# A routed expert layer: sorted rows kept as half-precision pairs, ten row buffers, pads written behind each expert's rows

## What was changed

Each token's row is stored as two float16 halves (high, low) in the same 130 words; the normalised float32 rows go to `y2`, which uses `x_sb`. The copy for the second choice is made by a DMA per batch. Pads are written only behind the last row of each expert (one 256-row write each, and one at the end). Ten row buffers stand in place of two; place and weight are read from them directly. The turned tile arrives as halves, and is copied whole out of its bank, by VectorE for even tiles and by ScalarE for odd ones. The turn is a product with a float16 identity. GpSimd computes the path mask of batch 3 and the low half of batch 0. The shared expert's first layer rotates over four banks, and VectorE casts every third of its high halves. Every load of sorted rows still waits for all scatters. The order on ScalarE, VectorE and TensorE between the sum and the shared expert changes as shown.

```diff
-CAPACITY = B * S
+CAPACITY = B * S + ET
 PAD_ROW = E * CAPACITY
-FILL_ROWS = 13
+POOL_PATH = B - 1
+ROW_HOMES = 10
...
         y = row_and_place[:, :, 0:H]
+        row_hi = row_and_place[:, :, 0:H // 2].bitcast(F16)
+        row_lo = row_and_place[:, :, H // 2:H].bitcast(F16)
+        y2 = x_sb
...
-        padding = x2[:].rearrange("p n d -> p (n d)")[:, 0:FILL_ROWS * (H + 2)]
+        padding = sb("padding", [P, PARTS, H + 2])
...
+        x_row, at = within(arena_f, B * S, (ROW_HOMES, PARTS * (H + 2)))
+        x_row = x_row.rearrange("p k (n d) -> p k n d", n=PARTS)
...
-        S_UP_BANKS = 0, 1
+        S_UP_BANKS = 0, 1, 6, 7
...
+        def cast_by_dve(n):
+            return n >= 3 and n % 3 == 0
...
+            def pad(first):
+                rows = sorted_dram.ap()[first, :].rearrange("(p n) d -> p n d", n=PARTS)
+                sp.dma_start(rows, padding[:]).then_inc(pads_out, 16)
+
+            sp.wait_ge(ffn_const_ready, 1)
+            pad(slice(PAD_ROW, PAD_ROW + ET))
+            for b in range(B):
+                if b:
+                    sp.wait_ge(row_lo_ready, b)
+                else:
+                    sp.wait_ge(row_lo_by_pool, 1)
+                sp.dma_start(row_and_place2[:, batch_tiles(b), 0:H], row_and_place[:, batch_tiles(b), 0:H]
+                             ).then_inc(second_in[b], 16)
+            sp.wait_ge(ends_ready, 1)
+            for e in range(E):
+                pad(bass.ds(sp.value_load(end_row[0:1, e:e + 1], min_val=0, max_val=PAD_ROW - ET), ET))
+
             sp.wait_ge(table_ready, 2)
+            sp.wait_ge(pads_out, 16 * (E + 1))
             sp.wait_ge(scattered, 16 * TOP * TILES)
-            for k in range(SLOTS):
-                load(k, k)
-            for j in range(SLOTS, EXPERT_TILES):
-                sp.wait_ge(xT_in_psum, j - SLOTS + 1)
-                sp.wait_ge(place_kept, j - SLOTS + 1)
-                load(j, j % SLOTS)
-                if j == SLOTS:
+            for j in range(EXPERT_TILES):
+                if j >= ROW_HOMES:
+                    done = j - ROW_HOMES
+                    sp.wait_ge(y_row_out[done % Y_SLOTS], 16 * PARTS * (done // Y_SLOTS + 1))
+                load(j, j % ROW_HOMES)
+                if j == ROW_HOMES:
                     sp.wait_ge(bias_cleared, 1)
-                if j < SLOTS + TILES:
-                    t = j - SLOTS
+                for t in range(max(0, 2 * (j - ROW_HOMES)), min(TILES, 2 * (j - ROW_HOMES + 1))):
                     sp.dma_start(bias_of_tile[t * E:(t + 1) * E, t * H:(t + 1) * H], down_b).then_inc(bias_in, 16)
...
+            pool.wait_ge(bounds_ready, 1)
+            pool.tensor_scalar(held[:, POOL_PATH], columns[0:SMALL], bounds[:, 0, POOL_PATH:POOL_PATH + 1],
+                               bounds[:, 1, POOL_PATH:POOL_PATH + 1], ALU.max, ALU.min).then_inc(pool_held, 1)
+            pool.wait_ge(pool_held, 1)
+            pool.tensor_tensor(held[:, POOL_PATH], held[:, POOL_PATH], columns[0:SMALL], ALU.subtract).then_inc(pool_held, 1)
+            pool.wait_ge(pool_held, 2)
+            pool.tensor_scalar(on_path[:, POOL_PATH], held[:, POOL_PATH], 0.0, None, ALU.is_equal).then_inc(path_by_pool, 1)
+            pool.iota(row_and_place2[:, :, H].bitcast(U32), pattern=[[P, TILES]], base=B * S, channel_multiplier=1
+                      ).then_inc(second_places, 1)
+            pool.wait_ge(row_hi_ready, 1)
+            pool.tensor_tensor(row_lo[:, batch_tiles(0)], y2[:, batch_tiles(0), :], row_hi[:, batch_tiles(0)], ALU.subtract
+                               ).then_inc(row_lo_by_pool, 1)
+            pool.wait_ge(second_places, 1)
+            pool.wait_ge(row_lo_by_pool, 1)
...
-                    if k:
-                        pool.wait_ge(second_rows, 1 + (t1 // TPB if i else B - 1))
                     for t in range(t0, t1):
+                        if k and t % TPB == 0:
+                            pool.wait_ge(second_in[t // TPB], 16)
+                        elif t and t % TPB == 0:
+                            pool.wait_ge(row_lo_ready, t // TPB)
...
-            def keep_place(j):
-                pool.wait_ge(x_row_in[j % SLOTS], 16 * (j // SLOTS + 1))
-                pool.tensor_copy(result_weight[:, j * PARTS:(j + 1) * PARTS], x_row[:, j % SLOTS, :, H + 1])
-                pool.tensor_copy(result_place[:, j * PARTS:(j + 1) * PARTS], x_row[:, j % SLOTS, :, H]
-                                 ).then_inc(place_kept, 1)
-
-            ahead = 2 * SLOTS
-            for j in range(ahead):
-                keep_place(j)
             for j in range(EXPERT_TILES):
-                if j + ahead < EXPERT_TILES:
-                    keep_place(j + ahead)
-                pool.wait_ge(place_kept, j + 1)
                 pool.wait_ge(y_row_ready, j + 1)
                 for n in range(PARTS):
-                    place_of = result_place[:, j * PARTS + n:j * PARTS + n + 1]
+                    place_of = x_row[:, j % ROW_HOMES, n, H:H + 1].bitcast(U32)
...
-            each = (PAD_ROW + ET) // P
-            pads = sorted_dram.ap().rearrange("(p j r) d -> p j (r d)", j=each // FILL_ROWS, r=FILL_ROWS)
             for n in range(2 * (E + 1) + 1):
-                if n == 2:
-                    act.wait_ge(ffn_const_ready, 1)
-                    act.dma_start(pads, padding.unsqueeze(1).to_broadcast([P, each // FILL_ROWS, FILL_ROWS * (H + 2)])
-                                  ).then_inc(zeroed, 16)
...
+            def high_rows(g):
+                act.wait_ge(y2_ready, TPB * (g + 1))
+                act.activation(row_hi[:, batch_tiles(g)], y2[:, batch_tiles(g), :], ACT.Copy).then_inc(row_hi_ready, 1)
...
             deviation(0)
             normalise(0)
             deviation(1)
+            turned_high(0)
+            high_rows(0)
+            deviation(2)
+            squash(0)
             normalise(1)
-            turned_high(0)
-            deviation(2)
             deviation(3)
-            squash(0)
+            turned_high(1)
             normalise(2)
-            turned_high(1)
             normalise(3)
             turned_high(2)
             turned_high(3)
+            high_rows(1)
             squash(1)
-            act.wait_ge(zeroed, 16)
+            high_rows(2)
+            high_rows(3)
...
+                    if not cast_by_dve(n):
+                        act.wait_ge(s_gelu_done, n + 1)
+                        act.activation(shared_hi[b][:, c, :], shared_g[:, n % 2, :], ACT.Copy).then_inc(s_hi_ready, 1)
...
-            def x_high(j, k):
+            def keep_turned(j, k):
                 act.wait_ge(xT_in_psum, j + 1)
-                act.activation(xT_hi[:, k, :], banks[XT_BANKS[k]][:, 0:ET], ACT.Copy).then_inc(xT_hi_ready, 1)
+                act.activation(xT[:, k, :], banks[XT_BANKS[k]][:], ACT.Copy).then_inc(xT_by_act, 1)
...
             turn_batch(0)
+            ask_gate(0)
             turn_batch(1)
-            ask_gate(0)
+            count_rows(0)
             turn_batch(2)
-            count_rows(0)
+            ask_gate(1)
             turn_batch(3)
-            for g in range(1, B):
-                ask_gate(g)
-            count_rows(1)
-            pe.wait_ge(x2_ready, B)
...
+                if n < 2:
+                    pe.wait_ge(x2_ready, n + 1)
+                elif n >= len(S_UP_BANKS):
+                    pe.wait_ge(s_gelu_done, n - len(S_UP_BANKS) + 1)
...
+                            if b == 0 and c == 1:
+                                count_rows(1)
...
-                pe.wait_ge(x_row_in[k], (j // SLOTS + 1) * 16)
-                for n in range(PARTS):
-                    mm = pe.transpose(banks[XT_BANKS[k]][:, n * P:(n + 1) * P], x_row[:, k, n, 0:H], ident[:])
+                home = j % ROW_HOMES
+                pe.wait_ge(x_row_in[home], (j // ROW_HOMES + 1) * 16)
+                for half in range(HALVES):
+                    for n in range(PARTS):
+                        mm = pe.matmul(banks[XT_BANKS[k]][:, half * ET + n * P:half * ET + (n + 1) * P],
+                                       x_row[:, home, n, half * H // 2:(half + 1) * H // 2].bitcast(F16), ident16[:],
+                                       start=True, stop=True)
...
+            def low_rows(g):
+                dve.wait_ge(row_hi_ready, g + 1)
+                dve.tensor_tensor(row_lo[:, batch_tiles(g)], y2[:, batch_tiles(g), :], row_hi[:, batch_tiles(g)],
+                                  ALU.subtract).then_inc(row_lo_ready, 1)
...
-            sum_stats(0)
-            hold(3)
+            first_stats(0)
+            rest_stats(0)
+            first_stats(1)
             spread(0)
-            trace(3)
-            sum_stats(1)
+            rest_stats(1)
+            first_stats(2)
             spread(1)
-            sum_stats(2)
-            sum_stats(3)
+            rest_stats(2)
             turned_low(0)
             spread(2)
-            spread(3)
+            first_stats(3)
             keep_logits(0).then_inc(logits_ready, 1)
```

(123 more changed lines are left out.)

73 lines of the change are left out of this document (37 added, 36 removed).

## The computation

```python
def _L0_xattn_ref(small, large):       # dynamic time warping of ctx against layernorm(x)
    D = _pairwise_euclidean(small, large)
    R = _dtw_cost(D)
    i_idx, j_idx, valid = _backtrack(R, T_small, T_large)
    return zeros.at[j_idx].add(small[i_idx] * valid)

def _L0_ffn_ref(x, gate_w, bias, up_w, up_b, down_w, down_b, sw_up, sb_up, sw_down, sb_down):
    scores = sigmoid(xf @ gate_w + bias)
    top_scores, top_idx = top_k(scores, 2)
    top_scores = top_scores / (sum(top_scores) + 1e-06)
    hact = gelu(einsum('th,ehi->tei', xf, up_w) + up_b)
    eo = einsum('tei,eih->teh', hact, down_w) + down_b
    combined = einsum('teh,te->th', eo * 0.1, w)
    shared = (gelu(xf @ sw_up + sb_up) @ sw_down + sb_down) * 0.1
    out = shared + combined
    return out / (max(abs(out), axis=-1) + 1e-06)

x = x + _L0_xattn_ref(ctx, _layernorm(x))
x = x + _L0_ffn_ref(_layernorm(x), ...)
```

## The kernel as it stood

| | |
|---|---|
| median of 3 runs | 278.06 us |
| the profiled execution, time / span | 277.87 us / 276.2 us |
| PE, DVE, ACT, POOL busy | 63%, 68%, 50%, 39% of the span |
| chain that ended last: DVE / POOL / issue / PE | 29% / 27% / 15% / 12% |
| chain: scatter to `sorted_dram` (L643) / to `expert_dram` (L664) | 11% / 14% |
| stretch 165 to 170 us: PE busy / 170 to 180 us | 4.56 us / 0.08 us |
| stretch 210 to 220 us: PE / DVE / ACT / POOL busy | 10.00 / 8.44 / 8.79 / 8.44 us |
| scatters of results (L664), every second one, start | 204.76, 207.63, 210.49 us |
| granted TensorE clock, 90 to 140 / 180 to 190 / 190 to 250 us | 0.50 / 0.65 / 1.00 |
| padding write: size, issue to landing | 8450 KB, 30.4 us |

### Its profile

One profiled execution on the slowest core, in us unless ns is written; L12 is line 12 of the kernel. 1 busy time (PEld: TensorE's weight loads), 2 busy tenths in 40 slices (PEclk: granted clock), 3 DMA queues, 4 the chain that ended last, 5 costly groups with the idle time before them and its releaser, 6 DMA issues.

```text
span 276.2 us, 5316 instructions
## 1 busy us (share of the span) xinstructions
PE 174.1 (63%) x1281; PEld 113.8 (41%) x1282; DVE 188.8 (68%) x931; ACT 139.4 (50%) x349; POOL 106.7 (39%) x203
## 2 busy tenths in 40 slices
PE   1592059713890001494377895089999999998691
PEld 0240023201230001382221332059999999996440
DVE  2852999999990671698895556047888888872044
ACT  5542038602630303239649981048888888882033
POOL 8400040000000002301577777324888888877000
PEclk9999558985898555555567999559999999999979
DMA  6002999999345000000011111122233232200545
GB/s 198 12 1 93 109 272 367 419 415 407 91 76 95 8 1 1 1 2 1 30 48 48 51 58 48 48 61 75 87 86 97 89 86 90 86 8 3 159 145 152
DMA packets 35522, 28.49 MB, mean 103 GB/s; under 512 B 15059, under 2 KB 31281, under 8 KB 35493
## 3 DMA queue, kind: packets, MB, share of 16 engines
q1 hardware_dynamic: 29190, 13.93, 21.0%
q10 hardware_dynamic: 3807, 9.98, 9.1%
q0 software_dynamic: 2496, 4.24, 4.7%
HBM read 12.57 MB, written 16.48 MB: 105 GB/s over the span
## 4 chain that ended last, share of the span: by engine, by line
DVE 29%; POOL 27%; issue 15%; PE 12%; DMA 9%; ACT 3%; DVEq 1%; ACTq 1%; SPq 1%; POOLq 0%
POOL expert_dram L664 14%; POOL sorted_dram L643 11%; DVE arena_b L1137 7%; DVE edge L1128 4%; DVE arena_f L1132 3%; PE bank L1074 3%; DVE arena_c L1129 3%; DVE arena_f L1139 2%; PE bank L882 2%; PE bank L880 2%; DMA arena_c<-expert_dram 2%; DVE stats L1083 1%; PE bank L916 1%; DMA choice_dram<-arena_f 1%; DMA ctx_sb<-in_ctx 1%
## 5 line engine op out<-in xcount | busy, mean ns | idle before, releaser
L664 POOL DMA_INDIRECT expert_dram<-arena_d,result_place x46 | 47.7, 1037 | 13.9 <-issue 12.2
L825 ACT ACTIVATE arena_f<-bank,tile_bias 128x256 f32<-128x256 f32 x92 | 36.3, 475 | 3.0 <-PE bank L983 2.5
L982 PE MATMUL bank<-arena_a,up_hi 128*128 128x256 f16 (+1 forms) x108 | 33.7, 312 | 0.0
L981 PE MATMUL bank<-down_hi,arena_d 128*128 x184 | 32.9, 219 | 1.0 <-DVE arena_g L1399 1.0
L1399 DVE TENSOR_TENSOR arena_g<-arena_f,arena_d 128x512 f16<-128x512 f32 x46 | 31.9, 694 | 1.6
L983 PE MATMUL bank<-down_hi,arena_g 128*128 x184 | 32.7, 219 | 0.0
L982 PE MATMUL bank<-down_lo,arena_d 128*128 x184 | 32.6, 219 | 0.0
L618 POOL COPY met_at<-arena_b 32x3 f16 (+1 forms) x26 | 3.9, 182 | 68.8 <-DVE arena_b L1197 64.6
L1137 DVE TENSOR_TENSOR_SCAN arena_b<-arena_c,edge,arena_a 64x33 f32<-64x33 f32 x92 | 25.6, 278 | 4.5 <-DMA arena_a<-dist_dram 4.5
L981 PE MATMUL bank<-arena_d,up_hi 128*128 128x256 f16 x92 | 26.2, 285 | 0.1
L983 PE MATMUL bank<-arena_d,up_lo 128*128 128x256 f16 x92 | 26.1, 284 | 0.0
(11 more groups left out here) (241 smaller groups left out, 464.0 us busy)
## 6 DMA issues: line engine op xcount, KB each, us to landing
sorted_dram<-x ACTq DMA_DIRECT2D x1, 8450.0 KB, 30.4
arena_g<-sorted_dram SPq DMA_DIRECT2D x23, 130.0 KB
arena_d<-in_L_ffn_up_w SPq DMA_DIRECT2D x6, 256.0 KB, 4.9
arena_d<-in_L_ffn_down_w SPq DMA_DIRECT2D x5, 256.0 KB, 4.9
x_sb<-in_x SPq DMA_DIRECT2D x4, 256.0 KB, 4.6
arena_b<-expert_dram SPq DMA_DIRECT2D x4, 256.0 KB, 5.1
arena_c<-expert_dram ACTq DMA_DIRECT2D x4, 256.0 KB, 6.0
out<-x_sb SPq DMA_DIRECT2D x4, 256.0 KB, 2.3
```

What stands on the lines that cost most here:

```text
L664: pool.indirect_dma_start(out=expert_dram.ap(), in_=y_row[:, j % Y_SLOTS, n, :], in_offset=None, out_offset=bass.IndirectOffsetOnAxis(ap=p ...
L825: last = act.activation(hid[:, k, m, cols], banks[UP_BANK + HALVES * k + m][:, cols], ACT.Gelu, bias=bias, scale=1.0 / WSCALE)
L981: pe.matmul(o, a_hi, b_hi, start=start, stop=False)
L982: pe.matmul(o, a_hi, b_lo, start=False, stop=False)
```

## On the chip

Change in run time: +0.47%.

The kernel after takes 277.24 us (median of 42 runs, 275.49 to 279.42), the kernel before 276.72 us (median of 42 runs beside it, 273.52 to 279.45). The ratio of the two, taken over all runs and not from the two medians, which are 0.5 us apart, is 1.0047, with a 95% interval of 1.0024 to 1.0070, so about 1.3 us more.

What follows compares the result with a forecast made beforehand. GpSimd's 32 scatters, then the expert loop on TensorE, set the end. Gains of 0.7 us (scatters) and 0.5 us (loop filling) sum to 1.2 us, as much again for row loads far ahead: 276.0 us, range 271.0 to 279.5.

Steps and rivals of the forecast that it cites:

- 0.7 us over the scatters of rows: From first routing to last sorted row: GpSimd's 32 scatters set the end; net win there about 0.7 us.
- while the expert loop fills: Start of the expert loop: one copy out of the turned tile, replacing cast and subtraction, wins about 0.5 us.
- row loads far ahead: Expert loop: loading sorted rows far ahead wins as much again as the other terms' 1.2 us.
- a late routing of batches 1 to 3 makes GpSimd wait: Second routing: slots ready at 143.5 us, GpSimd done with eight scatters at 142, so it waits.
- The row copy that GpSimd no longer makes there: Among GpSimd's scatters of rows: the only row copy on the path, 0.73 us, is taken off.
- the first scatter comes 1.3 us earlier: First batch's routing: high half no longer behind a second normalisation, so first scatter some 1.3 us earlier.
- nothing waited for the large padding write: Before the routing: the large padding write ran long before and nothing waited for it; removal given no gain.
- the pace: Expert loop: TensorE's order stays, four half products take the two float turns' 0.22 us; 2.86 us per tile for 23 tiles.
- The four banks for the shared expert: Shared expert: its four banks buy nothing, since its work ended at 170 us, before the scatters.

Runs made afterwards that it cites:

- the kernel with three placements undone: Kernel after with batch 3's mask on VectorE, low halves of batches 2 and 3 later, row count before shared expert's products; ratio 0.9917 to kernel before.

## Looking back

### Why the forecast of a small gain was wrong

The forecast was 276.0 us, a gain of about 2.1 us on the 278.06 us then known: 0.7 us over the scatters of rows, 0.5 us while the expert loop fills, and as much again, 1.2 us, for row loads far ahead (these add up to 2.4 us, a little more than the 2.1). Measured was a loss of 0.47% (0.24 to 0.70%), about 1.3 us. Four steps failed. VectorE's work beside the scatters was given no price and cost 2.42 us. The path mask on GpSimd was given no price and costs 1.24 us by itself in the kernel before, 0.43 us in the kernel after. The new order of routing was to bring the first scatter 1.3 us earlier and, with the mask back on VectorE, brought 0.31 us. The row loads far ahead brought nothing in the loop. In the other direction the large padding write was set at nothing, and leaving it out won 2.16 us in front. That 277.24 us lies only 1.2 us from 276.0 is luck: the kernel before runs at 276.72 us, not at 278.06, and these errors partly cancel.

**The main cause of the measured outcome is one GpSimd scatter held by VectorE.** The ninth scatter, the first of batches 1 to 3, took 3.39 us instead of 0.98, since the change put four 128x512 subtractions back to back on VectorE right behind the slots that release it; the next scatter came 3.70 us later instead of 1.28. GpSimd's scatters are one unbroken queue up to the loop, so this 2.42 us lies whole on the path up to the loop. With nothing but a wait behind each of the four subtractions the scatter took 1.38 us and the kernel 0.9989 (0.9952 to 1.0026) of the time before; the DMA copies of rows stood at the same place beside it. With the first two of them moved elsewhere it took 1.44 us, and the ratio was 0.9974 (0.9942 to 1.0007) instead of 1.0047. Forty scatters in the eight profiles that began under such a subtraction took longer than usual and ended 0.82 to 0.85 us after its end; held by one subtraction, a scatter lost up to 0.5 us. The one behind the four ended 0.84 us after the first break in VectorE's work, and so paid for the whole run. Behind two unbroken ones the scatter was let on after the first; why the longer run held it throughout is open, and so is which part of the chip is contended. The Trainium skill, GPSIMD Engine Reference, Key points, says that GpSimd shares its SBUF interfaces with VectorE and that instructions of VectorE with two SBUF inputs contend. The four subtractions have two SBUF inputs each, so the trace agrees. It agrees also in that subtractions of the same size with one input in PSUM held nothing: five scatters began 0.01 to 0.05 us behind the start of one and took 0.95 to 0.96 us, and the subtraction its usual 0.69. That a wait which leaves 0.04 us between them (142.84 + 0.67 to 143.55) is enough to let the scatter on is what the runs add.

**The step "a late routing of batches 1 to 3 makes GpSimd wait" was right, and it was sized fairly.** It named ScalarE's two further function loads and the count of rows behind two products of the shared expert. It put the wait at 1.5 us; GpSimd stood 1.21 us before the ninth scatter, of which 0.3 is the usual gap between two. In the kernel with the count of rows in front again, besides the mask on VectorE and the low halves later, that scatter began 0.87 us earlier after the first (10.43 instead of 11.30 us); the other two edits alone left it at 11.29 us each, so nearly the whole wait was the count's. The row copy that GpSimd no longer makes there was forecast at 0.73 us, and with the wait gone the stretch is 0.59 us shorter than in the kernel before (11.02 us), so that term was right too. What the forecast did not ask was what VectorE would be doing at the moment the slots came.

**The step "the first scatter comes 1.3 us earlier" failed twice.** It came 16.34 us after the path bounds, against 16.22 us before. First, the forecast gave no price to the path mask that went to GpSimd. Its three operations took 4.92 us, and VectorE's own masks beside them 0.79 and 1.33 us instead of 0.42:

```profile
114.83 2.21 POOL L660 TENSOR_SCALAR dist<-columns,bounds 77x512 f16<-77x512 f16 x1 [3.77 <-DVE bounds L1257]
...
115.20 0.79 DVE L1267 TENSOR_TENSOR dist<-dist,columns 77x512 bf16<-77x512 f16 x1
...
117.12 1.15 POOL L663 TENSOR_TENSOR dist<-dist,columns 77x512 f16<-77x512 f16 x1
117.22 1.33 DVE L1267 TENSOR_TENSOR dist<-dist,columns 77x512 bf16<-77x512 f16 x1
...
118.36 1.56 POOL L665 TENSOR_SCALAR dist<-dist 77x512 bf16<-77x512 f16 x1
```

These are the timelines of GpSimd and VectorE in the kernel after (start us, duration us, engine, line, operation). The mask alone, put into the kernel before, delayed its first scatter by 1.24 us. Second, the new order itself gave little. With the mask back on VectorE the first scatter came at 15.91 us after the bounds, only 0.31 us sooner than in the kernel before. The high half stands no more behind a second normalisation on ScalarE, as forecast, but TensorE turns the rows only when its 48 products of the sum are through: ScalarE had the rows ready earlier and then stood 1.02 us for the turned ones.

**The step "nothing waited for the large padding write" was wrong by 2.2 us, in the change's favour.** SyncE's issues stood while the write was in the DMA engines: single ones took up to 9.57 us, and the choices of the warping path, which are issued behind them, were read back from 80.22 us instead of 68.28. With the write put back alone the path bounds came at 117.18 us instead of 114.72, near the 116.88 of the kernel before. In the profiled stages this win covers most of the 2.8 us lost between the bounds and the tenth scatter. In the total it is less sure: with the write back the ratio rose by 0.3% only, within the intervals.

**Of the loop the pace was forecast right, the row loads far ahead were not.** GpSimd lost its small copies, yet 64.71 us stand against 64.65: TensorE set the pace and the four half products take the 0.22 us of the two float turns. The ten row buffers were forecast to win about 1.2 us, and with TensorE busy for 10.00 of 10 us in the loop already with two, there was nothing for them to win there. Filling the loop, from the last scatter of rows to the first of results, was forecast to gain 0.5 us and gained 0.70; whether by the single copy, as forecast, or by loads ahead no run separates. The four banks for the shared expert changed nothing on the path, as forecast: its work ended by 170 us in both kernels, and the last scatter of rows began after 174.

**What stays open.** The stages of the two profiled executions add up to -0.1 us, while 42 runs of each give a ratio that stands for +1.3 us and medians that differ by 0.5 us. The end of the kernel differs by 2 us between profiles that share its code (19.23 to 21.40 us behind the last scatter of results), which is more than the difference to be explained, so one pair of profiles can't close the sum. That the scatter's delay is the largest loss doesn't hang on this: by their ratios to the kernel before, the kernel with the waits was 0.6% faster than the kernel after (0.9952 to 1.0026 against 1.0024 to 1.0070, intervals that just touch), and the kernel with two subtractions moved 0.7% (0.9942 to 1.0007, clear of it). The 22 scatters behind the tenth took 28.5 to 30.0 us from kernel to kernel; the long ones among them begin under a subtraction of VectorE, but no run set out to move them.

### What to carry to other kernels

Before work is moved to VectorE, look at what GpSimd has to do at that moment: here four subtractions with two SBUF inputs each and no wait between them held one scatter for 2.4 us, about their own length of 2.48 us, and a wait behind each, at some 0.1 us, let it through. A large DMA that nobody waits for can still delay whoever issues DMAs meanwhile; look at the durations of the issues, not only at the waits. When a step is pulled forward on one engine, look at what the next engine still has in front of it. When a chain is one engine's queue, price each thing that touches that engine, also what the change puts there for an unrelated reason.

### What the runs showed of the hardware

- A GpSimd indirect scatter took 0.96 us in most places, and where it began under a 128x512 subtraction of VectorE with both inputs in SBUF it could be held until 0.82 to 0.85 us behind that one's end (40 scatters; up to 1.48 us, as at 162.67 us in the kernel with three placements undone). It took 1.44 us over two back to back and 3.39 us over four (2.48 us of them).
- Seven scatters that began 0.01 to 0.05 us behind the start of such a subtraction were not held and took 0.95 to 0.96 us; the subtraction took 0.73 to 0.77 us instead of 0.69. Three others that began 0.04 to 0.05 us behind took 1.48 us.
- Three waits of VectorE for its own result, between four subtractions, cost it 0.37 us (2.85 instead of 2.48 us), some 0.1 us each.
- GpSimd took 2.21 us for a 77x512 float16 `tensor_scalar` beside VectorE, which does the same in 0.41 us; VectorE's 77x512 `tensor_tensor` took 0.79 and 1.33 us beside GpSimd instead of 0.42. A small operation of VectorE (128x4) took 0.83 us instead of 0.16 beside GpSimd's 128x512 subtraction, which began at 123.81 us in the kernel after.
- With 8450 KB written by another queue, a DMA issue of 256 KB on SyncE's queue stood for up to 9.57 us and landed 23.9 us after its issue, against at most 1.36 us and 5.8 us in the kernel after, without it.
- The 16 products near the end that sum the results took 8.85 us in the kernel before and 8.76 us after, with a granted clock of 0.57 and 0.65 of full speed from 262 to 266 us, and 7.18 us in the kernel with the large write back, where it stayed at 1.00 in that stretch. Which of the two an execution meets was not settled.
